# Fifteen image units turned in the norms in place of eight, and fewer idle products, in two Fourier layers on eight cores

### What does this kernel compute?

```python
# layer 0, on n = group_norm(x), 32 groups
x_ft  = rfftn(n)[..., :16, :16, :]                 # 16 x 16 modes
spec  = irfftn(zero_padded(einsum('bxyi,xyio->bxyo', x_ft, w)))
x     = x + spec + (n @ skip_kernel + skip_bias)

# layer 1, on n = group_norm(x)
a     = rfft2(n)[:, :, :32, :32]                   # 32 x 32 modes
out   = irfft2(modes of einsum(a, fw1) and einsum(a, fw2))
x     = x + relu(out @ W + b + out)
```

### What does the change do?

`EARLY` goes from 8 to 15: seven more units are turned in `norms` and no longer in `mix`. Four units are turned right after the first norm's means, into the idle bank, both banks of U and the first bank of S; ScalarE takes these four before it takes U. The others go as before through three banks in turn: four within the mixing of layer 0's modes, five after it, two after the second means. Idle products go from 34 to 13 in the first place and from 20 to 4 in the second. The first skip product waits for the take of its bank, and so does the first transpose of a mixed mode.

```diff
--- before.py
+++ after.py
@@ -343,9 +343,10 @@
 
 
 XH = K0 // 2
-WARM = 6, 34, 20, 16
+WARM = 6, 13, 4, 16
 UW = 4
-EARLY = 8
+EARLY = 15
+EARLY_FIRST = 4
 
 
 def turned_unit(image, u):
@@ -430,7 +431,12 @@
         top, bottom = slice(0, C), slice(C, P)
         halves = (top, bottom)
         corner = U[:, :, :, 0:XH, 0:K0]
-        early_banks = [ps_idle[:, :]] + [b[:, :, :].rearrange("p k y -> p (k y)") for b in ps_U]
+        free_banks = [ps_idle[:, :]] + [b[:, :, :].rearrange("p k y -> p (k y)") for b in ps_U]
+        spectrum_banks = [b[:, :, :].rearrange("p a b -> p (a b)") for b in ps_S]
+
+        def early_bank(u):
+
+            return (free_banks + spectrum_banks)[u] if u < EARLY_FIRST else free_banks[(u - EARLY_FIRST) % 3]
 
         def input_modes(q, d, g):
 
@@ -490,29 +496,30 @@
             for q, d, g in ((0, 0, 1), (1, 0, 1), (0, 1, 1), (1, 1, 1)):
                 dst, src, scale = input_modes(q, d, g)
                 nc.scalar.activation(dst, src, ACT.Copy, scale=scale).then_inc(input_act, 1)
+
+            def take_early(units):
+                for u in units:
+                    act.wait_ge(early_turned, u + 1)
+                    nc.scalar.activation(turned_unit(image, u), early_bank(u).rearrange("p (v hh h) -> p v hh h", v=2, hh=2),
+                                         ACT.Copy).then_inc(early_taken, 1)
+
+            take_early(range(EARLY_FIRST))
             for n in range(4):
                 act.wait_ge(U_ready, n + 1)
                 nc.scalar.activation(U[:, n // 2, n % 2, :, :], ps_U[n % 2][:, :, :], ACT.Copy, scale=w["skip_scale"][:, n % 2:n % 2 + 1]
                                      ).then_inc(U_taken, 1)
-            def take_early(units):
-                for u in units:
-                    act.wait_ge(early_turned, u + 1)
-                    nc.scalar.activation(turned_unit(image, u), early_banks[u % 3].rearrange("p (v hh h) -> p v hh h", v=2, hh=2),
-                                         ACT.Copy).then_inc(early_taken, 1)
-
             for b in range(2):
                 if b == 1:
-                    take_early(range(3))
+                    take_early(range(EARLY_FIRST, EARLY_FIRST + 3))
                 act.wait_ge(picked_used, 4 * (b + 1))
                 for d in range(2):
                     for g in range(2):
                         dst, src, sign = spectrum_of(b, 0, d, g)
                         nc.scalar.activation(dst, src, ACT.Copy, scale=sign).then_inc(turned_act, 1)
 
-            take_early(range(3, 4))
-            take_early(range(4, 6))
+            take_early(range(EARLY_FIRST + 3, EARLY - 2))
             root(2)
-            take_early(range(6, EARLY))
+            take_early(range(EARLY - 2, EARLY))
             act.wait_ge(centered, 1)
             flat = U[:, :, 1, :, :]
             nc.scalar.activation(mixed_in[:, :, :, :, 1], flat, ACT.Copy, scale=rstd[:, 0:1]).then_inc(modes_act, 1)
@@ -664,7 +671,6 @@
                 nc.tensor.matmul(ps_small[:, 64:66], w["pair_mean"][:, :], sums[:, :], start=True, stop=True
                                  ).then_inc(means_ready, 1)
             group_means(3)
-            keep_busy(nc, ps_idle, w["eye"], WARM[1])
             def skip_modes(n):
 
                 q, g = divmod(n, 2)
@@ -673,6 +679,8 @@
                     pe.wait_ge(apply_low, 2)
                 if n >= 2:
                     pe.wait_ge(U_taken, n - 1)
+                else:
+                    pe.wait_ge(early_taken, 2 + n)
                 parts = [t.rearrange("p (k r y) -> p k r y", r=2, y=K1) for t in (modes_high, modes_low[:, :])]
                 for i, (a, b) in enumerate(((0, 0), (0, 1), (1, 0))):
                     for d, half in enumerate(halves):
@@ -688,6 +696,19 @@
                 nc.tensor.matmul(ps_small[:, 128:128 + C], products[top, :, :].rearrange("p d c -> p (d c)"), A[top, :],
                                  start=True, stop=True).then_inc(GA_ready, 1)
 
+            def turn_early(u):
+
+                if u >= EARLY_FIRST:
+                    pe.wait_ge(early_taken, max(u - 2, EARLY_FIRST))
+                    pe.wait_ge(U_taken, 4)
+                for e in range(4):
+                    last = nc.tensor.transpose(early_bank(u)[:, e * P:(e + 1) * P], turned_unit(image, u)[:, e // 2, e % 2, :],
+                                               w["eye"][:, :])
+                last.then_inc(early_turned, 1)
+
+            for u in range(EARLY_FIRST):
+                turn_early(u)
+            keep_busy(nc, spectrum_banks[1], w["eye"], WARM[1])
             pe.wait_ge(input_ready, 2)
 
             def mix(n):
@@ -709,19 +730,10 @@
 
             def turn(n):
                 pe.wait_ge(mix_picked, n + 1)
+                if n == 0:
+                    pe.wait_ge(early_taken, EARLY_FIRST)
                 nc.tensor.transpose(ps_S[n // 4][:, n % 4, :], picked[n % 2][:, :, :].rearrange("p q o -> p (q o)"), w["eye"][:, :]
                                     ).then_inc(picked_used, 1)
-
-            def turn_early(u):
-
-                if u >= 3:
-                    pe.wait_ge(early_taken, u - 2)
-                elif u >= 1:
-                    pe.wait_ge(U_taken, 4)
-                for e in range(4):
-                    last = nc.tensor.transpose(early_banks[u % 3][:, e * P:(e + 1) * P], turned_unit(image, u)[:, e // 2, e % 2, :],
-                                               w["eye"][:, :])
-                last.then_inc(early_turned, 1)
 
             for n in range(XH + 1):
                 if n < XH:
@@ -733,16 +745,16 @@
                 if 1 <= n < 5:
                     skip_modes(n - 1)
                 if n >= 5:
-                    turn_early(n - 5)
+                    turn_early(EARLY_FIRST + n - 5)
             pe.wait_ge(AGA_ready, 2)
             nc.tensor.matmul(ps_small[:, 192:193], scratch[top, :, :].rearrange("p d c -> p (d c)"), w["ones"][top, 0:1],
                              start=True, stop=True).then_inc(square_ready, 1)
-            turn_early(4)
-            turn_early(5)
+            for u in range(EARLY_FIRST + 4, EARLY - 2):
+                turn_early(u)
             keep_busy(nc, ps_S[0][:, :, :].rearrange("p a b -> p (a b)"), w["eye"], WARM[2])
             group_means(6)
-            turn_early(6)
-            turn_early(7)
+            turn_early(EARLY - 2)
+            turn_early(EARLY - 1)
             keep_busy(nc, ps_S[0][:, :, :].rearrange("p a b -> p (a b)"), w["eye"], WARM[3])
```

### Where does the old version spend its time?

How to read it: one execution, slowest core, us unless ns; L and a number is a source line. 1 busy time by engine, 2 the same in 40 slices (tenths; PEclk the granted TensorE clock), 3 DMA queues, 4 the chain that set the end, 5 groups by cost and what they waited for, 6 DMA issues and landing times. The chain is left out here.

```text
span 407.4 us, 8525 instructions; the slowest of 8 cores (389.3 to 407.4 us)
## 1 busy us (share of the span) xinstructions
PE 344.7 (85%) x3429; PEld 189.7 (47%) x3429; DVE 236.8 (58%) x410; ACT 209.8 (51%) x447; POOL 71.4 (18%) x130
## 2 busy tenths in 40 slices
PE   0768779998999759999899999999999994898880
PEld 0435447663373222354444444444443433787770
DVE  0579887447874823654454455655444334988881
ACT  2376874442346535564655556656545453665430
POOL 0023441020014000100000000000000151255550
PEclk9979999988878756888888889999999996999996
DMA  7999970399998982999979899999999950259997
GB/s 184 317 332 320 311 247 3 101 297 325 330 314 243 261 286 103 291 337 306 326 247 306 288 280 322 338 318 332 322 325 323 335 224 2 106 236 343 349 338 288
DMA packets 32903, 110.56 MB, mean 271 GB/s; under 512 B 3040, under 2 KB 5728, under 8 KB 32864
## 3 DMA queue, kind: packets, MB, share of 16 engines
q1 hardware_dynamic: 32576, 109.46, 81.6%
q10 hardware_dynamic: 288, 0.56, 0.6%
HBM read 93.23 MB, written 16.78 MB: 270 GB/s over the span
## 5 line engine op out<-in xcount | busy, mean ns | idle before, releaser
L1142 PE MATMUL ps_mix<-ring,padded 128*32 128x512 f32 x488 | 80.1, 668 | 3.3 <-DMA ring<-in_fw 3.2
L1030 DVE TENSOR_TENSOR x_turned<-ps_turn,x_turned 128x512 f16<-128x512 f32 x56 | 38.7, 691 | 55.3 <-ACT x_turned L954 55.0
L1165 PE MATMUL ps_y<-x_turned,apply 128*128 128x512 f16 x192 | 57.4, 411 | 5.8 <-ACT image L964 5.8
L964 ACT ACTIVATE image<-ps_y 128x512 f32<-128x512 f32 x64 | 38.3, 599 | 34.8 <-PE ps_y L1153 34.2
L224 DVE TENSOR_TENSOR parts<-image,parts 128x512 f16<-128x512 f32 (+1 forms) x58 | 42.4, 795 | 20.3 <-ACT parts L191 20.3
L264 PE MATMUL row_ps<-parts,dft_constants 128*64 128x512 f16 (+1 forms) x216 | 28.1, 387 | 22.3 <-DVE parts L224 22.0
L904 POOL COPY padded<-shared 128x32 f32<-128x32 f32 x64 | 14.5, 232 | 184.6 <-PE ps_mix L1142 179.3
L191 ACT ACTIVATE parts<-image 128x512 f16<-128x512 f32 (+1 forms) x72 | 35.2, 568 | 22.4 <-DMA image<-in_x 22.4
L1130 PE MATMUL ps_turn<-constants,image 128*128 128x128 f32 x224 | 36.3, 287 | 0.0
L1395 PE MATMUL ps_wave<-late_constants,high_tile 128*128 128x256 f16 x128 | 29.7, 273 | 6.6 <-DVE low_tile L1352 6.6
L1165 PEld LDWEIGHTS ps_y<-x_turned,apply 128*128 128x128 f16 x192 | 15.6, 103 | 39.4 <-issue 31.8
(11 more groups left out here) (165 smaller groups left out, 490.3 us busy)
## 6 DMA issues: line engine op xcount, KB each, us to landing
ring<-in_fw SPq DMA_DIRECT2D x122, 512.0 KB, 8.0
out_y<-image SPq DMA_DIRECT2D x14, 1024.0 KB, 7.0
image<-in_x SPq DMA_DIRECT2D x12, 1024.0 KB, 23.0
shared<-in_conv SPq DMA_DIRECT2D x9, 512.0 KB, 10.5
ring<-in_conv SPq DMA_DIRECT2D x7, 512.0 KB, 12.1
shared<-in_fw SPq DMA_DIRECT2D x6, 512.0 KB, 14.3
image<-in_x SPq DMA_DIRECT2D x8, 256.0 KB, 9.5
image<-in_x SPq DMA_DIRECT2D x4, 512.0 KB, 15.4
```

The costliest lines, as they stand in the source:

```text
L964: nc.scalar.activation(image_of(u), ps_y[:, :].rearrange("p (v hh h) -> p v hh h", v=2, hh=2), ACT.Copy, scale=1 / 16).then_inc(y_taken, 1)
L1030: nc.vector.tensor_tensor(part_of(u, 1), turned_of(u), part_of(u, 0), ALU.subtract).then_inc(turn_split, 1)
L1142: last = nc.tensor.matmul(ps_mix[k % 2][32 * j:32 * (j + 1), :, :].rearrange("p e o -> p (e o)"), padded[:, s, j, :], weights[:, j % 2 * 5 ...
L1165: nc.tensor.matmul(ps_y[:, :], apply[:, q, :], x_turned[u % 2][:, p, :], start=(n == 0), stop=False)
```

### How fast was the old version?

| | before |
|---|---|
| time, median of 3 runs | 408.6 us (405.84 to 409.19) |
| profiled execution | 409.35 us, span of its slowest core 407.4 us |
| spans of the cores in it | 389.3 to 407.4 us |
| TensorE busy | 344.7 us (85%) |
| VectorE, ScalarE, GpSimd busy | 236.8, 209.8, 71.4 us |
| moved by DMA | 110.56 MB, mean 271 GB/s |
| mean granted clock of the slowest core | 0.886 |

### What did the forecast say?

The prediction took TensorE and the weight stream together to bound the kernel where the seven units leave their transposes. From 408.6 us it took 3.5 us gain and added 0.2 us for copies: 405.3 us, range 401.0 to 409.5.

### What happened to the run time?

Run time went down by 0.52%.

| | before | after |
|---|---|---|
| time, median of 20 runs each | 407.63 us (404.62 to 409.84) | 405.37 us (402.52 to 407.62) |
| ratio to before, 95% interval | | 0.9948 [0.9926, 0.9970] |
| profiled execution | 409.35 us, span 407.4 us | 406.92 us, span 404.9 us |
| TensorE, its weight loads, ScalarE busy | 344.7, 189.7, 209.8 us | 345.2, 185.9, 213.4 us |
| spans of the cores in it | 389.3 to 407.4 us | 395.9 to 404.9 us |

The change makes the kernel 0.5% faster, 2.3 us. TensorE's busy time hardly moves, because the transposes have only changed places with idle products. What moved is where they stand.

What follows compares the result with a forecast made beforehand.

Steps and rivals of the forecast that it cites:

- the mix was bound by TensorE and the stream together: First transposes of the mix: TensorE busy 9.75 of 10 us, DMA share 0.99, later 0.72 and 0.88.
- beyond some 5 us the stream would be the limit: Mix: the stream stood still 2.8 and 2.4 us in two stretches, so about 5 us of delay can go.
- seven units take 4.0 us from TensorE's queue: Mix, about 170 to 192 us: a unit of four transposes costs TensorE 0.57 us; 3.5 us counted as gain.
- the gain first empties the ring and is cashed in later: Mix: the stream is already full at the removed transposes, so 3.5 us is gained where it had stood still.
- the norms take the units almost free: Norms: 37 idle products, 5.2 us, go; 28 transposes, 4.0 us, come; three more ScalarE copies, 1.8 us, fit 3.31 us idle.
- The copies ahead of U: Norms: four ScalarE copies, 2.4 us, run beside the first mixing, nearly hidden; 0.2 us charged.
- The other side: Norms 2 us longer, lower clock lasting into the mix, 413 us; chance 0.12 for slower by over 1%.

### Why was the prediction right in direction and time, and wrong in one term?

The main cause of the result: seven units without their four transposes make the mix of layer 1 shorter, by about 2.4 us, because TensorE set its pace there up to about 240 us; with only these transposes put back in the changed kernel the time was 408.83 us, ratio to before 1.0005 [0.9979, 1.0032], against 0.9948 [0.9926, 0.9970] with them gone. It is not more, because a wait for ScalarE and an empty ring took the place of some of the transposes, and because the weight stream is nearly as slow as TensorE.

That the measured 405.37 us lies within 0.1 us of the forecast of 405.3 us is luck. The forecast was a gain of 3.3 us off 408.6 us; the gain measured is 2.3 us, off 407.63 us, which more runs gave for the kernel before.

- That the mix was bound by TensorE and the stream together: right. TensorE was busy 78.05 of 80 us between 160 and 240 us before, at a DMA share of 0.92. With 21 us of transposes left out beyond the change, only 3.4 us more were won, and the stream ran at 321 GB/s and a share of 0.98 on the slowest core. The forecast that beyond some 5 us the stream would be the limit fits this run: its gain over the kernel before is 5.5 us (ratio 0.9865 [0.9821, 0.9908]) for 25 us of transposes. The Trainium skill, page "HBM Reference", section "Specifications (TRN2)", gives an effective 358 GB/s per core where both cores of a pair read. Here, from 240 to 300 us with the DMA engines busy 97 to 101% of the time, the cores moved 319 to 332 GB/s, and the highest figure of a shorter stretch shown is 338 GB/s, so this case meets its limit below that figure.
- That seven units take 4.0 us from TensorE's queue, of which 3.5 us are cashed in: this is the term that was mis-sized. The traces show 2.4 to 2.5 us, by the times at which the units' results are copied. A step without transposes was 2.39 us long against 2.88 us with them, 0.49 us a unit and not 0.57 us, which is 3.4 us for seven. Then two waits came up in the place of the transposes, for which the prediction had no term: for ScalarE's copy of the unit before, where two units share a step (0.78 us against 0.25 us with the transposes put back, on every core), and for the ring (0.39 and 0.75 us on two cores around 180 and 187 us, 2.9 us in sum over eight cores, none with the transposes put back). Taken off 3.4 us, 0.5 and 0.4 us a core leave 2.5 us. The transposes of the unit in the shared step saved nothing, and those of the last of the seven 0.2 us that were lost at once.
- That the gain first empties the ring and is cashed in later, where the stream had stood still: right in its course. TensorE had its 2.5 us about 58 us into the mix, while the chunks of weights landed only 0.3 us earlier than with the transposes put back; about 30 us later they landed 2.5 us earlier, and the share of the stream at 200 to 210 us was 0.89 in place of 0.80. What the prediction did not ask is whether the ring holds enough at the moment at which TensorE becomes faster: on five of the eight cores it ran empty between 170 and 188 us. That the standstills still left could be used as well was not shown: with three of the four transposes of the next nine units left out too (3.9 us), whose place lies nearer to them, the time fell by 0.6 us more, which the intervals do not tell from nothing.
- That the norms take the units almost free, in place of idle products: right. With the mix put back as it was and the norms left as changed, the ratio to before was 1.0005 [0.9979, 1.0032]; the norms take 38.8 us on undisturbed cores after, 39.0 us before, and ScalarE keeps 1.94 us of idle time ahead of the second root. The copies ahead of U were charged at 0.2 us, which no run here tells from zero.
- The other side, that fewer idle products would let the clock fall or the copies hold back the first skip product, giving 413 us: did not come about. Three cores of eight did run at 1.2 GHz for 14 to 17 us of the norms, against one before, and their norms took 44.4 us in place of 38.8; in the one execution that was profiled they were the three slowest cores. That looked like this case, but five idle products more in the changed kernel, which brought the standstill ahead of the mixing back from 0.96 to 0.31 us, left two such cores and a ratio of 0.9969 [0.9945, 0.9994], and five fewer in the kernel before gave two as well, at a ratio of 1.0015 [0.9991, 1.0038]. The Trainium skill, page "TensorE: Matmul & The Clock Gate", Part 4, says that a transpose does not count as activity for the clock the way other products do. That rule would make the exchange of idle products for transposes risky; the traces do not bear out a cost here, as the kernel before with no added transposes, only five idle products fewer, had two fallen cores too, and the kernel with the most transposes left out of the mix, and the same norms as after, had none. What starts such a fall stays open, and so does how much of the time of the slowest core it costs over many runs.

The first explanation, from the two profiles alone, was that 4 to 5 us were won and half given back because TensorE stood idle longer ahead of the mixing. Neither half was borne out: the mean mix is 2.7 us longer with the transposes put back, and changing the length of the idle time alone, in either kernel, moved the ratio by no more than the intervals allow for chance. One execution of eight cores carries differences of 2 us in a stage that are chance: on cores at 0.81 that had not fallen, the mean mix was 206.6 us before and 204.9 us with the transposes put back, two kernels whose times are the same; single cores lie between 203.8 and 208.9 us.

### What carries over to other kernels?

Work taken from an engine that shares the limit with a stream is worth its length only as far as the buffer between them lasts: the stream makes up later, where it had stood still, what has been drawn from the buffer first, and no more than that. Before counting a removed instruction in full, look at what stood behind it in the same program order: a wait that it covered (here for a copy out of the only bank) comes to light. And where cores run at clocks of their own and the slowest one counts, put the one suspected cost back and time it over many runs before a difference between two profiles is explained.

### What did the runs show of the hardware?

On cores at 0.81, this level began 80 to 82 us into the span and ended 160.2 us later in the profile of before and 162.8 to 164.3 us later in all six others, among them the kernel before with five idle products fewer. It was not unbroken: on every core of every profile, fallen or not, the clock stood at 0.50 for 7 to 17 us from 140 to 154 us on, early in the mix. A fall to 1.2 GHz early in the norms costs a core 5.6 to 6.3 us there, and its mix is then 0.7 to 1.7 us shorter than that of its neighbours in the later profiles. The stream's share in that stretch is 0.80 against 1.01: it has filled the ring meanwhile, which may be why.
